# Audio tower: the expert weights of the two block mixtures are all issued from SyncE's DMA queue

### What is the reference?

```python
# layer 2: 64 experts, top 6, SwiGLU, two shared experts besides
y = sum(gate[e] * (silu(x @ Wg[e]) * (x @ Wu[e])) @ Wd[e] for e in top6(x))
# layer 3: 8 experts, top 1, hidden width 512, with biases
y = relu(x @ W1[e] + b1[e]) @ W2[e] + b2[e]     # e = top1(x)
```

### What does the change do?

GpSimd's block in `block_experts` goes, with its semaphores. SyncE loads the weights of all `G` blocks of a group, one after the other, behind the group's rows, and TensorE waits for one semaphore, whose count covers all `G` blocks. `G` is 4 in the layer-2 mixture and 2 in the layer-3 one.

```diff
-        BY_POOL = G // 2
-        w_in_pool = [c.pool_dma_sem(f"w_in_pool{r}") for r in range(RING)]
         W_INC = 16 * (2 if relu else 1)
...
-        @block.gpsimd
-        def _(pool):
-            def load(n, r, fresh):
-
-                if not fresh:
-                    pool.wait_ge(y_done, n - RING + 2)
-                for b in range(BY_POOL):
-                    weights(pool, n, b, r, w_in_pool[r])
-
-            for r in range(RING):
-                load(r, r, True)
-            with pool.Fori(1, GROUPS // RING) as i:
-                for r in range(RING):
-                    load(RING * i + r, r, False)
-
         @block.sync
         def _(sp):
             def load(n, r, fresh):
...
                 sp.dma_start(rows[r][:], slots_in[ts(n, G * P), :].rearrange("(b p) d -> p b d", p=P)).then_inc(rows_in[r], 16)
                 if not fresh:
                     sp.wait_ge(y_done, n - RING + 2)
-                for b in range(BY_POOL, G):
+                for b in range(G):
                     weights(sp, n, b, r, w_in[r])
...
             def up(n, r, ring):
                 p = r % 2
                 pe.wait_ge(xT_ready, n + 2)
-                pe.wait_ge(w_in[r], W_INC * (G - BY_POOL) * (ring + 1) + 1)
-                pe.wait_ge(w_in_pool[r], W_INC * BY_POOL * (ring + 1))
+                pe.wait_ge(w_in[r], W_INC * G * (ring + 1) + 1)
```

### What did one profiled run look like?

The page is one execution under the profiler, slowest core; times in us unless marked ns, Lnnn a source line. Parts: engine busy times, 40 slices in busy tenths (PEclk is TensorE's granted clock), DMA queues, the critical chain, the costliest instruction groups (busy, mean ns, idle before and its releaser), DMA issues. The chain is left out here.

```text
span 2930.4 us, 43691 instructions
## 1 busy us (share of the span) xinstructions
PE 1939.0 (66%) x12014; PEld 1447.6 (49%) x12014; DVE 1049.3 (36%) x2792; ACT 680.2 (23%) x1544; POOL 753.2 (26%) x1064
## 2 busy tenths in 40 slices
PE   4799999554489744899256382088600298996875
PEld 2378888422256433899224270088600044663864
DVE  1333333465444444122676651033212301554200
ACT  0322222203423310344022000023200144223032
POOL 0001111000033124122700067622377401330223
PEclk8899999676676755899568556599855599555587
DMA  1510000041000020676100011199711100000063
GB/s 39 172 53 0 0 0 0 7 163 28 4 1 0 2 53 14 193 226 200 41 6 1 6 35 47 51 332 340 255 45 45 47 0 0 0 0 0 17 217 115
DMA packets 215101, 201.92 MB, mean 69 GB/s; under 512 B 26025, under 2 KB 187948, under 8 KB 214815
## 3 DMA queue, kind: packets, MB, share of 16 engines
q1 hardware_dynamic: 156857, 124.94, 14.5%
q0 software_dynamic: 26368, 60.47, 6.6%
q10 hardware_dynamic: 31808, 15.73, 1.8%
HBM read 151.86 MB, written 50.10 MB: 69 GB/s over the span
## 5 line engine op out<-in xcount | busy, mean ns | idle before, releaser
L2197 POOL DMA_INDIRECT slots_in<-moe_xtok,moe_slot x168 | 176.0, 1048 | 221.6 <-DVEq L2273 169.7
L2524 POOL DMA_INDIRECT gather_got<-slots_out,moe_slot x168 | 181.8, 1082 | 83.9 <-issue 50.6
L337 PEld LDWEIGHTS lstm_zl<-lstm_h,lstm_u 128*128 128x128 f32 x1440 | 169.5, 193 | 62.3 <-issue 62.3
L337 PE MATMUL lstm_zl<-lstm_h,lstm_u 128*128 128x64 f32 x1440 | 166.5, 274 | 0.0
L2477 DVE COPY experts_xT<-experts_x_ps 128x512 f32<-128x512 f32 (+1 forms) x68 | 42.8, 629 | 343.3 <-PE experts_x_ps L2366 343.3
L2383 PE MATMUL experts_up_ps<-experts_xT,experts_w 128*128 128x128 f32 x1088 | 142.1, 286 | 31.8 <-DMA experts_w<-in_L_ffn_W 21.9
L616 POOL TENSOR_TENSOR att_km<-a_k,att_head_mask 128x360 f32<-128x360 f32 x128 | 98.7, 792 | 207.4 <-PE att_vT_ps L724 206.6
L2383 PEld LDWEIGHTS experts_up_ps<-experts_xT,experts_w 128*128 128x128 f32 x1088 | 131.5, 198 | 40.5 <-issue 20.4
L2537 PE MATMUL gather_back<-ident,gather_mix 120*128 120x120 f32 x24 | 6.4, 421 | 207.9 <-DVEq L2570 207.9
L2366 PE MATMUL experts_x_ps<-ident,experts_rows 128*128 128x128 f32 x240 | 38.8, 280 | 139.0 <-DMA experts_rows<-slots_in 139.0
L246 ACT ACT_TABLE_LOAD x11 | 14.1, 1283 | 478.7 <-PEq L77 478.7
(11 more groups left out here) (462 smaller groups left out, 4221.4 us busy)
## 6 DMA issues: line engine op xcount, KB each, us to landing
expert_w<-in_L_ffn_w SPq DMA_DIRECT2D x128, 256.0 KB, 3.5
experts_w<-in_L_ffn_W SPq DMA_DIRECT2D x104, 192.0 KB, 4.8
experts_w<-in_L_ffn_W POOLq DMA_DIRECT2D x104, 192.0 KB, 5.3
slots_in<-zeros SPq DMA_DIRECT2D x1, 13312.0 KB, 48.8
experts_rows<-slots_in SPq DMA_DIRECT2D x52, 256.0 KB, 5.8
slots_out<-experts_y ACTq DMA_DIRECT2D x52, 256.0 KB, 5.1
sink_gates<-gate_rows SPq DMA_DIRECT2D x6, 1920.0 KB, 8.3
experts_w<-in_L_ffn_W POOLq DMA_DIRECT2D x16, 514.0 KB, 4.6
```

What stands on the lines that cost most here:

```text
L337: mm = pe.matmul(z0[:, place0[g], :], u0[:, q, g * P:(g + 1) * P], h0[:, q, :], start=False, stop=(g == G0 - 1 and q == H0 - 1), skip_grou ...
L2197: pool.indirect_dma_start(out=slots_in, out_offset=bass.IndirectOffsetOnAxis(ap=s.slot[:, j, t:t + 1], axis=0), in_=s.xtok[:, j, :], in_of ...
L2524: pool.indirect_dma_start(out=got[i % 2][:, q, t, :], out_offset=None, in_=slots_out, in_offset=bass.IndirectOffsetOnAxis(ap=s.slot[:, QT ...
```

### How long did it take before?

| | |
|---|---|
| time, median of 2 runs | 2937.94 us (2933.08 to 2942.81) |
| the profiled execution | 2931.94 us, span 2930.4 us |
| PE / DVE / ACT / POOL busy | 66% / 36% / 23% / 26% of the span |
| mean DMA rate over the span | 69 GB/s |
| weight loads of the layer-2 mixture (192 KB each) | 104 from SyncE, 104 from GpSimd |
| weight loads of the layer-3 mixture (514 KB each) | 16 from SyncE, 16 from GpSimd |

### What happened to the run time?

New time over old: 1.0303, so slower.

The changed kernel took 3026.64 us (median of 2 runs, 3026.03 to 3027.24) against 2937.94 us before; the ratio is 1.0303, 95% interval 1.0275 to 1.0332: slower. Its profiled execution took 3027.24 us with a span of 3025.6 us.

The account below looks back on a forecast made before the run. SyncE's queue was to become the layer-2 mixture's limit at 5.48 us a group: 48 x 1.73 = 83 us, plus 1 us for the later first group, on 2937.9 us gave 3022 us, range 2998 to 3045.

Parts of the forecast that it names:

- SyncE has no room for two more loads: Layer-2 mixture: SyncE's queue, 3.08 us busy of 3.75 us a group, can't fit two more loads at 2.40 us.
- TensorE will starve about a third of the time: Layer-2 mixture: with SyncE's queue as the limit, TensorE lacks work about a third of the time.
- 5.48 us a group, 1.73 us more: Layer-2 mixture: SyncE's new time per group, 1.28 + 1.53 + 2.40 + 0.27 us; over 48 groups 83 us.
- Mostly the table lookup: SyncE, layer-2 mixture: what the 1.20 us between issues of two weight loads was said to consist of.
- 1 us for the later first group: Start of the layer-2 mixture: 1 us added because the first group comes later.
- TensorE's slower clock is absorbed: Layer-2 mixture: where TensorE's clock falls from starving, the ring of four buffers mostly absorbs it; no time added.
- The queue overlaps its lookups: Strongest case against, layer-2 mixture: 1.20 us is latency overlapped by four loads in a row; about 2930 us; within 2% 0.05.
- The layer-3 mixture counts nothing: Layer-3 mixture: one more weight load with bias costs SyncE about 1.6 us, but TensorE bounds the stage; 0 us.
- GpSimd's freed time is on no path: GpSimd, no longer loading weights: the time it saves shortens nothing; no gain counted.

### Why was the prediction right?

**The main cause.** The kernel lost 89 us because SyncE's queue became the limit of the layer-2 mixture: each weight load needs the number of its expert, which the queue reads from a table into a register first, and four lookups with four loads and the rows take 5.7 us of SyncE per group, where a group had taken 3.87 us. In the profiles the stage grew from 212.0 to 307.2 us and the rest of the span stayed at 2718.4 us. Three runs carry the cause. With the lookups taken out and everything else left on the one queue, the kernel took 2916.31 us. With the lookups kept and half the bytes in each layer-2 load behind the first four groups, it took 3029.3 us. With two lookups a group added to the kernel before and no load moved, that kernel went from 2935.51 to 2976.82 us.

**"SyncE has no room for two more loads": right.** It was read from two views of before: the timeline, with 3.08 us of work in a period then taken as 3.75 us, and the queue's waits, 28.7 us in 190 us. After the change the queue waits for nothing at all, while the DMA share falls from 1.06 to 0.79 and TensorE's matmuls from 224 to 143 in 30 us. In each of the 48 groups behind the four fetched ahead TensorE's first matmuls on the weights start within 0.09 us of the landing of the last of the four loads. "TensorE will starve about a third of the time" held as well: it was busy for 20.44 of 30 us.

The Trainium skill, "DMA: Bandwidth & Descriptors", section "Issuing engines are not separate DMA queues", says that issuing from several engines saves only the sequencer's time for starting a DMA, usually small beside the transfer. The first half agrees: without lookups one queue of loads, with ScalarE's stores, reached 373 GB/s where three queues had 349 GB/s. The second half holds here for the issue alone, 0.33 us against 2.6 us from issue to landing. It does not carry to what the sequencer really does for such a load: with its lookup it held the queue for 1.17 us or more, four times a group, and that set the time.

**"5.48 us a group, 1.73 us more": the sizes were a little off on both sides.** Over the 47 periods behind the fetched-ahead groups the old period was 3.87 us, not the 3.75 us of the one window it was read from, which was one of the two with the most matmuls. The new one was 5.73 us. An undisturbed load follows the one before by 1.17 us, where 1.20 us was taken. But in 38 of the 48 groups one of the four reads of the table took 0.61 us on average in place of 0.27 us (25 times ahead of the second load, 10 times ahead of the third, 3 times ahead of the fourth), so that the three gaps were 1.36, 1.25 and 1.22 us on average. From the last load to the next rows it was 0.67 us, where 0.60 us was taken, as every fourth group, the last of a turn of the loop, has 1.0 us there. So 1.85 us a group, 87 us in all, where the forecast had 83 us. "Mostly the table lookup", said of the 1.20 us, was about right for the whole lookup, 0.6 to 0.8 us; the read itself is 0.27 us of it.

**"1 us for the later first group": too small.** SyncE is the limit from the first issue on, so the four groups fetched ahead took 20.8 us in place of 11.3 us, and all 9.5 us of it count, less 1.3 us at the stage's end. Matmuls on weights did start only 0.8 us later (7.5 us behind the first rows in place of 6.7 us); but this is not the measure, as the later groups are paced by the issues, not by the first matmul. The terms 87.1 + 9.5 - 1.3 give the 95.2 us between the profiled spans. Against these the forecast sum of 84 us was 11 us short. Against the 88.7 us of the medians it was 5 us short, because the profiled execution of before was 6 us quicker than its median: that much of the closeness is luck, and where in the kernel those 6 us lie stays open.

**"TensorE's slower clock is absorbed": it did fall and cost nothing.** The granted clock in windows of 30 us went from 1.00 to between 0.89 and 0.94, and in 14 of the 48 groups behind the four fetched ahead the 16 up-projection matmuls took 2.7 to 3.7 us in place of 2.02 us. SyncE's queue never waited for TensorE in the stage, so no slow group delayed a load.

**"The queue overlaps its lookups" (the strongest case against): refuted.** With all four lookups put ahead of the four loads the kernel took 3025.99 us, the same as the changed one; each further lookup cost 0.63 us there. Nor did GpSimd's competing loads stretch the step from load to load: with them gone it was still 1.17 us. The Trainium skill, "DMA: Bandwidth & Descriptors", section "Latency and other measured facts", puts the floor of a `tensor_load` at about 600 ns. The 0.63 us agree with it if the whole lookup is meant, register operations and check included; the TENSOR_LOAD instruction by itself took 0.27 us in this trace, less than that floor, and there the measurement decides.

**"The layer-3 mixture counts nothing": right.** With the change in that mixture alone the kernel took 2933.39 us against 2936.64 us, ratio 0.9992 (0.9982 to 1.0001). One more weight load with its bias took 1.8 us of SyncE there, where about 1.6 us was forecast, and cost nothing.

**"GpSimd's freed time is on no path": right for this change, not in general.** With lookups on SyncE it can't show, since SyncE sets the pace. Without any lookup, the kernel with all loads on SyncE took 2916.31 us, 19.2 us less than the kernel before; with GpSimd's half kept and its lookups with it, and only SyncE's lookups gone, it took 2927.05 us, 9.6 us less than the kernel before. Whether the 9.6 us between the two are GpSimd's lookups, its way of issuing, or which experts are read, stays open.

### What carries over to other kernels?

Price a queue as an engine: add up everything in its stream for one period (loads, lookups, waits that are met) and compare that with the stage's period, before moving loads onto it. The number of bytes did not tell it here. A load whose address is looked up at run time cost its queue more than twice what the same load cost at a known address (1.17 and 0.49 us), so such loads want to be spread over the issuing engines, or their lookups taken away, even where one queue could move all the bytes. Read the old period over the whole stage and not over one window, and let a limit that starts with the first issue count from there.

### What was not expected of the hardware?

- A weight load at a known address followed the one before by 0.37 to 0.49 us, nearly all of it the issue itself (0.33 us for the first of a group, 0.44 to 0.45 us for the others); one with its lookup by 1.17 us. In the trace the read of the table is 0.27 us of that; the register operations, the check of the range and the issue of the load make 0.63 us, and 0.28 us lie between the instructions.
- In 38 of the 48 groups behind the four fetched ahead, in the changed kernel, one of the four table reads took 0.40 to 0.78 us, never the first one. In the kernel before it was 5 of SyncE's 96 reads in those groups. Where two idle lookups a group were added to the kernel before, it was 31 of 192. What makes a read slow stays open; no run separated it.
- Taking away SyncE's two lookups of a group in the kernel before gained 9.6 us (ratio 0.9969, 0.9957 to 0.998), although its queue was counted waiting for 0.6 us a group. A later refill of the ring could do that, and so could the few experts that were read in that run; which it was is not shown.
